# Cross attention's row maxima, one behind every tile across batch borders, and three weight pieces placed one tile later

## The chip, the cores and the metric

The kernel runs on all 8 cores of one Trainium2 chip. Each core computes 4 of the 32 sequences of one decoder layer, with its own copy of the weights, and the cores do not talk to each other. The metric is the device time in microseconds (us) of the slowest core; the median over several executions is given. A core has five engines that run their own instruction streams and meet at semaphores: TensorE (PE, matmuls), VectorE (DVE), ScalarE (ACT), GpSimd (POOL) and SyncE (SP, which here issues nearly all DMAs).

## The reference

One layer with a normalization behind each part: grouped self attention over 56 rows, cross attention over 1500 context rows with 8 heads, and a mixture of 8 experts (the best two per row) beside a shared expert.

```python
x = _layernorm(x + _L0_attn_ref(x, Wq, Wk, Wv, Wp, bp))
x = _layernorm(x + _L0_xattn_ref(x, ctx_768, Wq, Wk, Wv, Wo, bo))   # softmax(q k^T / 8) v, 8 heads, 1500 keys
x = _layernorm(x + _L0_ffn_ref(x, ...))                             # top-2 of 8 experts + shared expert
```

x is 32 x 56 x 128, ctx_768 is 32 x 1500 x 96. The softmax of the cross attention subtracts the maximum of each row; what follows is about where these maxima are computed.

## The kernel before, in words

The 4 sequences of a core are called batches, n = 0 to 3, and two of them form a pair (p = 0, 1) in the stages that are not cross attention. Everything is in one list, SCHEDULE, that `schedule()` writes out; every engine walks through this list in order and executes its own part of each item, so the list sets the order of the work on each engine. Between engines only semaphores order the work.

Float32 products are taken in parts: a "hi" part (rounded copy made by ACT) and a "lo" part (the rest, subtracted by POOL or DVE). So the context of a batch comes in three chunks of 500 rows, item ("ct", n, c): ACT copies ct_hi, POOL subtracts ct_lo; its values come in three parts, ("v", n, part): ACT v_hi, POOL v_lo. The expert weights come in nine pieces, ("w", i): ACT copies gu_hi or wd_hl, POOL subtracts (L1123, one operation of 128x768). Each of these items also makes SP issue the load that next uses the same buffer, once POOL has finished with it.

Cross attention of one batch runs over STEPS = 12 tiles of 125 keys. For tile (n, t) the list has, in this order:

- ("scores", n, t): three matmuls of 448 columns on PE (L643 to L645), keys by queries.
- behind every odd tile ("exp", n, u): ACT computes the exponential of two tiles twice (L831 to p_hi, L833 to p_whole).
- ("lo", n, u): DVE subtracts p_lo = p_whole - p_hi (L954, 125x896), three tiles behind the scores.
- ("max", n + 1, k): a matmul of the next batch's queries (rows r) with a chunk of its context on PE (L622, 112x500), then a reduction on DVE (L946, mx). There are MAXES = 12 of them per batch. PE may start number k only when DVE has finished number k - 2, since two PSUM banks (ps_a0, ps_a1) are used in turn.
- ("sums", n, t - 4): three matmuls (L658 to L660) that add the weighted values of a tile four steps back; at an even tile they wait for p_lo.

Behind the last of the 12 maxima DVE reduces them to a row (L949, negm). At tile (n, 10) stands ("mrow", n + 1): PE turns this row by four small matmuls (L566) and ACT copies it into the queries as an extra row, so that the scores of the next batch come out with the maximum already subtracted. mrow waits for negm, and everything behind it on PE waits with it. mrow 1, mrow 2 and mrow 3 below are the ones at tiles (0, 10), (1, 10) and (2, 10).

In the tiles of batch 0 the second pair's self attention is finished in between, in the "lane": S5 (transpose), S6 (projection), stats1 (DVE statistics, then two small POOL operations rstd, L1091 and L1093), x1 (DVE normalizes to x_ln, L926; POOL then makes x_rows), S7 (transpose of x_ln on PE, waits for x1; ACT copies), S8 in two halves (the cross queries, PE L556, copied to xq_hi by ACT) and xq_lo (DVE, L938). All lane items share one PSUM bank, so each waits until the one before it was read out. At tile (n, 4) ACT copies the finished sums of batch n - 1 ("save", u_s), and the sums of the next batch start over in that PSUM bank.

What decides where the maxima stand are two lines of the loop:

```python
first, count = sum(paces[n][:t]) + (0 if n else ahead), sum(paces[n][t:t + 1])
add(*(("max", n + 1, k) for k in range(first, first + count)))
```

The first three maxima of batch 1 stand ahead of the tile loop; the others of batch 1 stand at tiles (0, 2) to (0, 9), those of batch 2 at (1, 1) to (1, 8), and those of batch 3 at (2, 0) to (2, 8), one or two behind a tile.

Of the kernel before, what the change touches and what calls it, by code (L numbers as in the profile page):

```python
# [17 lines left out]
B = B_ALL // CORES  # L18
# [14 lines left out]
MAXES = ROWS * CHUNKS  # L33
# [27 lines left out]
def schedule():  # L61

    plan = []

    def add(*items):
        plan.extend(items)

    def groups(name, p, *gs):
        add(*((name, p, g) for g in gs))

    add(("fill", 9, 0), ("S0k", 0), ("k_low", 0), ("masks", 0), ("S0q", 0), ("q_low", 0), ("masks", 1), ("S0k", 1),
        ("S0q", 1), ("S1", 0, 0), ("S1", 0, 1), ("prod_qk", 0), ("S1", 0, 2), ("S1", 0, 3), ("ct", 0, 0), ("prod_qk", 1),  # L80
        ("qk_out", 0), ("S2", 0), ("k_low", 1), ("q_low", 1), ("prod_qk", 2), ("ct", 0, 1))
    groups("S3", 0, 0, 1, 2, 3)
    add(("S1", 1, 0))
    groups("S4", 0, 0, 1, 2, 3)
    add(("prod_qk", 3), ("qk_out", 1), ("O", 0), ("ct", 0, 2), ("S1", 1, 1), ("S5", 0), ("S1", 1, 2), ("S6", 0),
        ("stats1", 0), ("S1", 1, 3), ("prod_vo", 0), ("prod_vo", 1), ("vo_out", 0), ("x1", 0), ("S2", 1), ("S7", 0),
        ("v", 0, 0), ("S8", 0, 0), ("S3", 1, 0), ("max", 0, 0), ("max", 0, 1), ("S8", 0, 1), ("w", 0))

    between = {3: [("S3", 1, 1), ("xq_lo", 0, 0)], 4: [("v", 0, 1), ("S3", 1, 2)],
# [3 lines left out]
    for k in range(2, MAXES):  # L93
        add(("max", 0, k), *between.get(k, ()))
        if k in (2, 5, 6, 8, 9, 10):
            add(("fill", 1, 1))
    add(("mrow", 0), ("max", 1, 2), ("fill", 2, 2))

    ahead = 3
    paces = {0: (0, 0, 1, 1, 1, 1, 1, 1, 1, 2), 1: (0, 1, 2, 1, 2, 1, 2, 1, 2), 2: (1, 1, 2, 1, 2, 1, 2, 1, 1)}
    lane = {(n, 10): [("mrow", n + 1)] for n in range(B - 1)}
    lane |= {(0, 0): [("S5", 1)], (0, 2): [("S6", 1), ("stats1", 1)], (0, 4): [("x1", 1)], (0, 5): [("S7", 1)],
             (0, 7): [("S8", 1, 0)], (0, 9): [("xq_lo", 1, 0)],
             (1, 0): [("S8", 1, 1)], (1, 3): [("xq_lo", 1, 1)]}

    after = {(3, 0): [("Y", 0, 0)], (3, 1): [("Y", 0, 1)], (3, 2): [("Y", 0, 2), ("stats2", 0)], (3, 4): [("x2", 0)],
             (3, 5): [("X2T", 0)], (3, 7): [("logits", 0)], (3, 9): [("gate", 0, 0)], (3, 10): [("gate", 0, 1)],  # L110
             (3, 11): [("gate", 0, 2)]}
    weights = {(0, 0): 2, (0, 5): 3, (0, 9): 4, (1, 3): 5, (1, 8): 6, (2, 3): 7, (2, 7): 8}
    for n in range(B):
        for t in range(STEPS):
            add(("scores", n, t))
            if t == 4 and n:
                add(("save", n - 1))
            if t % 2:
                add(("exp", n, t // 2))
            add(*lane.get((n, t), ()))  # L120
            if (n, t) in weights:
                add(("w", weights[n, t]))
            if t % 2 and t >= 3:
# [12 lines left out]
            if t == 0 and 0 < n < B - 1:
                add(("ct", n + 1, 2))
            if (n, t) == (0, 2):
                add(("ct", 1, 2))
            if t in (6, 8) and n + 2 < B:  # L140
                add(("ct", n + 2, (6, 8).index(t)))
            if t == 11 and n + 1 < B:
                add(("v", n + 1, 0))
            if t in (1, 5) and n:
                add(("v", n, 1 + t // 5))


    def unit(m):
        for name, j in (("gu", m), ("hid", m), ("turn", m - 1), ("split", m - 1), ("down", m - 2)):
            if 0 <= j < PAIRS * UNITS:  # L150
                add((name, j))

    add(("lo", B - 1, USES - 1), ("sums", B - 1, 8), ("sums", B - 1, 9), ("gu", 0), ("gu", 1), ("sums", B - 1, 10),
        ("sums", B - 1, 11), ("hid", 0), ("hid", 1), ("save", B - 1), ("turn", 0), ("split", 0), ("gu", 2), ("hid", 2),
        ("Y", 1, 0), ("turn", 1), ("split", 1), ("Y", 1, 1), ("down", 0), ("Y", 1, 2), ("stats2", 1))
    between = {3: [("x2", 1)], 4: [("X2T", 1)], 5: [("logits", 1)], 7: [("gate", 1, 0)], 8: [("gate", 1, 1)],
               9: [("gate", 1, 2)], 10: [("early", 0)], 11: [("out", 0)], 12: [("put", 0)], 18: [("early", 1)]}
    for m in range(3, PAIRS * UNITS + 2):
        unit(m)
# [26 lines left out]
def bass_decoder_layer(nc, x_t, x_n, ctx_n, ctx_t, s_w, s_wp_t, s_bias, x_wqk, x_wvo, gate_w, w_all, consts, out):  # L186
    with ExitStack() as ctx:
        def sb(name, shape, dt=F32):
            return ctx.enter_context(nc.sbuf_tensor(name, shape, dt))
# [13 lines left out]
        def sems(names):  # L203
            return [sem(name) for name in names.split()]
# [57 lines left out]
        xq_lo = sb("xq_lo", [CX, B, XR], F32R)  # L262
# [51 lines left out]
        cthi_set, ctlo_set, vhi_set, vlo_set, negm_set, xq_hi_set, x2t_hi_set, u_set, ry_set, acc_set = sems(  # L314
            "cthi_set ctlo_set vhi_set vlo_set negm_set xq_hi_set x2t_hi_set u_set ry_set acc_set")
# [8 lines left out]
        def wait(eng, s, n):  # L324

            if n > 0:
                eng.wait_ge(s, n)
# [39 lines left out]

        def max_of(n, k):

            if n:  # L370
                return k % ROWS, k // ROWS
            return k // 6 * 2 + k % 2, k % 6 // 2

# [77 lines left out]
        def _(pe):  # L451
# [164 lines left out]
            def maxima(item, n, k):  # L616

                (r, chunk), s = max_of(n, k), n % 2
                pe.wait_ge(xq_hi_set, 1 if n == 0 and k < 6 else 2 * (n // 2 + 1))
                pe.wait_ge(cthi_set, CHUNKS * n + chunk + 1)  # L620
                wait(pe, a_max, MAXES * n + k - 1)
                mm(ps_a[k % 2][0:PT, 0:CHUNK], xq_hi[0:CX, n, r * PT:(r + 1) * PT],  # L622
                   ct_hi[0:CX, s, chunk * CHUNK:(chunk + 1) * CHUNK], start=True, stop=True).then_inc(a_full, 1)
# [89 lines left out]
            def fill(item, count, stage):  # L713
# [3 lines left out]
                for _ in range(count):  # L717
                    mm(ps_b[0][:, stage - 1, :] if stage else ps_a[0][:, :], warm[:, 0:128], warm[:, :], start=True, stop=True)  # L718

            stages = {"S0q": S0q, "S0k": S0k, "S1": S1, "S2": S2, "S3": S3, "S4": S4, "O": O, "S5": S5, "S6": S6, "S7": S7,  # L720
                      "S8": S8, "mrow": mrow, "Y": Y, "X2T": X2T, "logits": logits, "prod_qk": prod_qk,
                      "prod_vo": prod_vo, "max": maxima, "scores": scores, "sums": sums, "gu": gu, "turn": turn_hid,
                      "down": down, "fill": fill}
            pe.wait_ge(warm_set, 1)
# [145 lines left out]
        def _(dve):  # L870
# [339 lines left out]
```

## Time and profile before

| | us |
|---|---|
| median of 3 runs | 154.31 (154.28 to 154.41) |
| the profiled execution's own time | 153.13 |
| its span, first to last instruction, slowest core (6) | 151.3 |
| spans of the 8 cores | 150.5 to 151.3 |
| PE busy in the span | 135.2 (89%) |
| DVE busy | 106.4 (70%) |
| ACT busy | 91.2 (60%) |
| POOL busy | 68.8 (45%) |

The time of an execution is about 1.8 us above the span of its slowest core, since it holds what lies around the span. The rows are those of core 6. The tile loop of batches 0 to 2, which the change touches, runs from 37.8 us (first scores) to about 97 us. Matmuls are pipelined: a row's duration reaches past the start of the next matmul, so the step from one start to the next is what a matmul costs.

### The profile page before, as it was taken

Reading aid. Unit: us, or ns where it says so; the run is one execution under the profiler, and the core shown is the slowest. Engines: PE = TensorE matmul, PEld = TensorE weight load, DVE = VectorE, ACT = ScalarE, POOL = GpSimd, SP = SyncE. Lnnn points to the kernel's source line nnn. Section 1 sums busy time; section 2 is a strip of 40 time slices with the busy share of each in tenths; the row PEclk is TensorE's granted clock in tenths of the full one; section 3 lists DMA queues with packets and bytes.
Section 4 is the critical chain, followed back from the end, with each engine's and each line's share of the span. In section 5 each row is a group of like instructions: output and inputs, shape, how many; then the busy total and the mean of one; then the engine's idle time right before and its main releaser. Section 6 shows DMA issues by size and latency. Waiting matters only on the chain.

```text
span 151.3 us, 2216 instructions; the slowest of 8 cores (150.5 to 151.3 us)
## 1 busy us (share of the span) xinstructions
PE 135.2 (89%) x735; PEld 103.9 (69%) x735; DVE 106.4 (70%) x222; ACT 91.2 (60%) x164; POOL 68.8 (45%) x74
## 2 busy tenths in 40 slices
PE   6998987997979979988899999998999979999960
PEld 2865555554768858766788688886887758768840
DVE  0277373969498764899978986697477696798651
ACT  3555624854796759794967958759559424443420
POOL 8915353569499566455739475233620011301001
PEclk9999999999999999999999999999999999999998
DMA  4899951044732513105230003100000000000000
GB/s 121 177 225 177 204 161 45 0 116 159 185 112 55 156 49 104 51 0 157 102 105 0 0 0 104 53 0 0 0 0 0 4 0 2 2 0 9 11 0 15
DMA packets 4675, 10.07 MB, mean 67 GB/s; under 512 B 660, under 2 KB 2884, under 8 KB 4664
## 3 DMA queue, kind: packets, MB, share of 16 engines
q1 hardware_dynamic: 4520, 9.78, 24.8%
q10 hardware_dynamic: 144, 0.15, 0.4%
q8 instruction: 6, 0.10, 0.3%
q14 instruction: 5, 0.04, 0.1%
HBM read 9.81 MB, written 0.11 MB: 66 GB/s over the span
## 4 chain that ended last, share of the span: by engine, by line
PE 59%; DVE 28%; POOL 4%; issue 4%; ACT 3%; POOLq 0%; DVEq 0%
DVE mx L946 7%; PE ps_a L622 6%; DVE p_lo L954 6%; PE ps_u L658 5%; PE ps_u L659 5%; PE ps_u L660 5%; PE ps_b L644 4%; PE ps_b L643 4%; PE ps_b L645 4%; DVE r_ln L971 3%; PE ps_a L718 3%; PE ps_a L676 2%; PE ps_a L678 2%; PE ps_b L708 2%; PE ps_a L677 2%
## 5 line engine op out<-in xcount | busy, mean ns | idle before, releaser
L946 DVE TENSOR_REDUCE mx<-ps_a 112x1 f32<-112x500 f32 x48 | 31.2, 671 | 9.4 <-PE ps_a L622 9.0
L954 DVE TENSOR_TENSOR p_lo<-p_whole,p_hi 125x896 fp32r<-125x896 f32 x24 | 31.5, 1314 | 5.5 <-ACT p_whole L833 5.5
L831 ACT ACTIVATE p_hi<-ps_b 125x896 fp32r<-125x896 f32 x24 | 22.1, 920 | 17.7 <-PE ps_b L645 17.6
L833 ACT ACTIVATE p_whole<-ps_b 125x896 f32<-125x896 f32 x24 | 21.9, 914 | 0.0
L622 PE MATMUL ps_a<-ct_hi,xq_hi 96*112 96x500 f32 x48 | 19.4, 424 | 2.5 <-DVE mx L946 2.0
L1117 POOL TENSOR_TENSOR v_lo<-v_raw,v_hi 125x384 fp32r<-125x384 f32 x12 | 13.2, 1104 | 13.7 <-ACT v_hi L734 13.7
L658 PE MATMUL ps_u<-p_hi,v_hi 125*97 125x448 f32 x48 | 18.2, 380 | 0.7 <-DVE p_lo L954 0.7
L1111 POOL TENSOR_TENSOR ct_lo<-ct_raw,ct_hi 96x500 fp32r<-96x500 f32 x12 | 16.7, 1398 | 4.6 <-ACT ct_hi L734 4.6
L643 PE MATMUL ps_b<-xq_hi,ct_hi 97*125 97x448 f32 x48 | 18.0, 374 | 0.3 <-ACT p_whole L833 0.3
L1091 POOL TENSOR_TENSOR rstd<-mv,eps 112x1 f32<-112x1 f32 x6 | 2.8, 462 | 33.0 <-DVE mv L922 33.0
L644 PE MATMUL ps_b<-xq_lo,ct_hi 96*125 96x448 f32 x48 | 17.7, 368 | 0.0
L659 PE MATMUL ps_u<-p_lo,v_hi 125*97 125x448 f32 x48 | 17.6, 366 | 0.0
L660 PE MATMUL ps_u<-p_hi,v_lo 125*96 125x448 f32 x48 | 17.6, 366 | 0.0
L645 PE MATMUL ps_b<-xq_hi,ct_lo 96*125 96x448 f32 x48 | 17.5, 366 | 0.0
L1123 POOL TENSOR_TENSOR gu_lo<-w_raw,gu_hi 128x768 fp32r<-128x768 f32 x6 | 12.0, 1992 | 10.4 <-ACT gu_hi L734 10.4
L846 ACT ACTIVATE p_s<-ps_a 112x256 f32<-112x256 f32 x18 | 6.9, 385 | 12.9 <-PE ps_a L678 12.8
L622 PEld LDWEIGHTS ps_a<-ct_hi,xq_hi 96*112 96x112 f32 x48 | 8.3, 174 | 7.0 <-issue 5.7
L1123 POOL TENSOR_TENSOR wd_hl<-w_raw,wd_hl 128x768 fp32r<-128x768 f32 x3 | 7.9, 2643 | 7.6 <-ACT wd_hl L734 7.6
L1037 DVE SCALAR_TENSOR_TENSOR ct_raw<-ps_a,wt,p_s 112x256 f32<-112x256 f32 x16 | 7.7, 482 | 4.2 <-ACT p_s L846 3.9
L643 PEld LDWEIGHTS ps_b<-xq_hi,ct_hi 97*125 97x125 f32 x48 | 8.9, 186 | 2.6 <-issue 0.7
L644 PEld LDWEIGHTS ps_b<-xq_lo,ct_hi 96*125 96x125 f32 x48 | 9.0, 188 | 0.9
L645 PEld LDWEIGHTS ps_b<-xq_hi,ct_lo 96*125 96x125 f32 x48 | 9.0, 188 | 0.8
(224 smaller groups left out, 288.6 us busy)
## 6 DMA issues: line engine op xcount, KB each, us to landing
w_raw<-in_w_all SPq DMA_DIRECT2D x9, 384.0 KB, 3.4
ct_raw<-in_ctx_t SPq DMA_DIRECT2D x12, 187.5 KB, 5.9
v_raw<-in_ctx_n SPq DMA_DIRECT2D x4, 562.5 KB
p_whole<-in_x_wqk SPq DMA_DIRECT2D x1, 448.0 KB, 7.5
p_whole<-in_x_wvo SPq DMA_DIRECT2D x1, 448.0 KB, 9.8
cst<-in_consts SPq DMA_DIRECT2D x1, 180.0 KB, 3.3
sw<-in_s_w ACTq DMA_DIRECT2D x1, 145.5 KB, 3.2
xt<-in_x_t SPq DMA_DIRECT2D x1, 112.0 KB, 3.4
```

The costliest lines, as they stand in the source:

```text
L622: mm(ps_a[k % 2][0:PT, 0:CHUNK], xq_hi[0:CX, n, r * PT:(r + 1) * PT], ct_hi[0:CX, s, chunk * CHUNK:(chunk + 1) * CHUNK], start=True, stop= ...
L643: mm(dst, ct_hi[:, s, keys], xq_hi[:, n, :], start=True, stop=False)
L644: mm(dst, ct_hi[0:CX, s, keys], xq_lo[:, n, :], start=False, stop=False)
L645: ins = mm(dst, ct_lo[:, s, keys], xq_hi[0:CX, n, :], start=False, stop=True)
L658: mm(ps_u[0:CX + 1, 0:XR], v_hi[0:KT, s, t, :], hi, start=(t == 0), stop=False, skip_group_check=True)
L659: mm(ps_u[0:CX + 1, 0:XR], v_hi[0:KT, s, t, :], lo, start=False, stop=False, skip_group_check=True)
L660: ins = mm(ps_u[0:CX, 0:XR], v_lo[0:KT, s, t, :], hi, start=False, stop=(t == NT - 1), skip_group_check=True)
L831: act_f(p_hi[use % 3][0:KT, :, :], src, ACT.Exp, scale=X_SCALE)
L833: act_f(p_raw[use % 2][0:KT, :, :], src, ACT.Exp, scale=X_SCALE).then_inc(exp_raw, 1)
L946: reduce(mx[:, r, chunk:chunk + 1], ps_a[k % 2][0:PT, 0:CHUNK], AX.X, ALU.max).then_inc(a_max, 1)
L954: tt(p_lo[use % 3][0:KT, :, :], p_raw[use % 2][0:KT, :, :], bits(p_hi[use % 3][0:KT, :, :]), ALU.subtract).then_inc(plo_set, 1)
L1123: ptt(lo, w_source(i), bits(hi), ALU.subtract).then_inc(w_pool, 1)
```

## The change

The list is built with the same items in another order; no item is added or dropped, and the order of SP's DMAs does not change. Three things move:

- The maxima of batches 1 to 3 form one sequence, of which the first three still stand ahead of the loop. From tile (0, 1) on one stands behind every tile, with no pause at a batch's end: max (2, 0) and (2, 1) stand at tiles (0, 10) and (0, 11), max (3, 0) and (3, 1) at (1, 10) and (1, 11). The last of a batch stands at (n, 9), the tile before mrow.
- For that, batch 2 takes its maxima in the order that needs only the first half of its queries for the first six, S8's second half moves from (1, 0) to (0, 11), and xq_lo's halves move a tile forward. x1 moves from (0, 4) to behind the lo of (0, 3).
- Weight piece 2 moves from (0, 0) to (0, 2), behind stats1; pieces 5 and 7 move from tile 3 to tile 4, behind save; piece 8 moves from (2, 7) to (2, 8).

```diff
-    ahead = 3
-    paces = {0: (0, 0, 1, 1, 1, 1, 1, 1, 1, 2), 1: (0, 1, 2, 1, 2, 1, 2, 1, 2), 2: (1, 1, 2, 1, 2, 1, 2, 1, 1)}
+    maxes = [(n, k) for n in range(1, B) for k in range(MAXES)][3:]
     lane = {(n, 10): [("mrow", n + 1)] for n in range(B - 1)}
-    lane |= {(0, 0): [("S5", 1)], (0, 2): [("S6", 1), ("stats1", 1)], (0, 4): [("x1", 1)], (0, 5): [("S7", 1)],
-             (0, 7): [("S8", 1, 0)], (0, 9): [("xq_lo", 1, 0)],
-             (1, 0): [("S8", 1, 1)], (1, 3): [("xq_lo", 1, 1)]}
-
-    after = {(3, 0): [("Y", 0, 0)], (3, 1): [("Y", 0, 1)], (3, 2): [("Y", 0, 2), ("stats2", 0)], (3, 4): [("x2", 0)],
+    lane |= {(0, 0): [("S5", 1)], (0, 2): [("S6", 1), ("stats1", 1)], (0, 5): [("S7", 1)],
+             (0, 7): [("S8", 1, 0)], (0, 8): [("xq_lo", 1, 0)],
+             (0, 11): [("S8", 1, 1)], (1, 2): [("xq_lo", 1, 1)]}
+
+    after = {(0, 3): [("x1", 1)], (3, 0): [("Y", 0, 0)], (3, 1): [("Y", 0, 1)], (3, 2): [("Y", 0, 2), ("stats2", 0)], (3, 4): [("x2", 0)],
...
-    weights = {(0, 0): 2, (0, 5): 3, (0, 9): 4, (1, 3): 5, (1, 8): 6, (2, 3): 7, (2, 7): 8}
+    weights = {(0, 2): 2, (0, 5): 3, (0, 9): 4, (1, 4): 5, (1, 8): 6, (2, 4): 7, (2, 8): 8}
...
-            if n + 1 < B:
-                first, count = sum(paces[n][:t]) + (0 if n else ahead), sum(paces[n][t:t + 1])
-                add(*(("max", n + 1, k) for k in range(first, first + count)))
+            if t or n:
+                add(*(("max", *m) for m in maxes[:1]))
+                del maxes[:1]
...
-            if n:
+            if n % 2:
                 return k % ROWS, k // ROWS
             return k // 6 * 2 + k % 2, k % 6 // 2
...
-                pe.wait_ge(xq_hi_set, 1 if n == 0 and k < 6 else 2 * (n // 2 + 1))
+                pe.wait_ge(xq_hi_set, 2 * (n // 2) + (1 if n % 2 == 0 and k < 6 else 2))
```

Line numbers of the changed kernel are one lower behind the list. On VectorE around mrow 2, tiles (1, 7) to (1, 11), the list before puts the maxima in twos and threes between the p_lo (L954), and the row negm of batch 2 ahead of the p_lo of tiles (1, 6) and (1, 7):

```order
L954 TENSOR_TENSOR p_lo2<-p_whole,p_hi2 125x896
L946 TENSOR_REDUCE mx<-ps_a1 112x1
L946 TENSOR_REDUCE mx<-ps_a0 112x1
L946 TENSOR_REDUCE mx<-ps_a1 112x1
L949 TENSOR_REDUCE negm<-mx 112x4
L954 TENSOR_TENSOR p_lo0<-p_whole,p_hi0 125x896
L954 TENSOR_TENSOR p_lo1<-p_whole,p_hi1 125x896
```

In the changed list the same tiles read:

```order
L953 TENSOR_TENSOR p_lo2<-p_whole,p_hi2 125x896
L945 TENSOR_REDUCE mx<-ps_a1 112x1
L945 TENSOR_REDUCE mx<-ps_a0 112x1
L953 TENSOR_TENSOR p_lo0<-p_whole,p_hi0 125x896
L945 TENSOR_REDUCE mx<-ps_a1 112x1
L948 TENSOR_REDUCE negm<-mx 112x4
L945 TENSOR_REDUCE mx<-ps_a0 112x1
L953 TENSOR_TENSOR p_lo1<-p_whole,p_hi1 125x896
```

There are two maxima between two p_lo everywhere now; negm stands behind the p_lo of tiles (1, 6) and (1, 7) instead of ahead of it, and the first maximum of batch 3 follows at once. On TensorE at the same place, from tile (1, 8)'s maxima to mrow 2 (L566), the list before has:

```order
L622 MATMUL ps_a0<-ct_hi,xq_hi 112x500
L622 MATMUL ps_a1<-ct_hi,xq_hi 112x500
L658 MATMUL ps_u<-p_hi2,v_hi 97x448
L659 MATMUL ps_u<-p_lo2,v_hi 97x448
L660 MATMUL ps_u<-p_hi2,v_lo 96x448
L643 MATMUL ps_b0<-xq_hi,ct_hi 125x448
L644 MATMUL ps_b0<-xq_lo,ct_hi 125x448
L645 MATMUL ps_b0<-xq_hi,ct_lo 125x448
L658 MATMUL ps_u<-p_hi2,v_hi 97x448
...
L566 MATMUL side<-ident_r,negm 97x112 x4
L658 MATMUL ps_u<-p_hi0,v_hi 97x448
```

and the changed one, from tile (1, 9)'s maximum:

```order
L621 MATMUL ps_a1<-ct_hi,xq_hi 112x500
L657 MATMUL ps_u<-p_hi2,v_hi 97x448
L658 MATMUL ps_u<-p_lo2,v_hi 97x448
L659 MATMUL ps_u<-p_hi2,v_lo 96x448
L642 MATMUL ps_b1<-xq_hi,ct_hi 125x448
L643 MATMUL ps_b1<-xq_lo,ct_hi 125x448
L644 MATMUL ps_b1<-xq_hi,ct_lo 125x448
L565 MATMUL side<-ident_r,negm 97x112 x4
L621 MATMUL ps_a0<-ct_hi,xq_hi 112x500
L657 MATMUL ps_u<-p_hi0,v_hi 97x448
```

Six matmuls stand between the last maximum and mrow now, where there were twelve, and one maximum of the following batch stands behind mrow. On GpSimd between tiles (0, 0) and (0, 5) the list before has weight piece 2 ahead of the second pair's rstd:

```order
L1123 TENSOR_TENSOR gu_lo<-w_raw,gu_hi 128x768
L1091 TENSOR_TENSOR rstd1<-mv1,eps 112x1
L1093 TENSOR_TENSOR rstd1<-rstd1,nhalf 112x1
L1111 TENSOR_TENSOR ct_lo<-ct_raw,ct_hi 96x500
L1106 TENSOR_TENSOR x_rows1<-x_ln1,bias2 112x128
```

and the changed one behind it:

```order
L1090 TENSOR_TENSOR rstd1<-mv1,eps 112x1
L1092 TENSOR_TENSOR rstd1<-rstd1,nhalf 112x1
L1122 TENSOR_TENSOR gu_lo<-w_raw,gu_hi 128x768
L1110 TENSOR_TENSOR ct_lo<-ct_raw,ct_hi 96x500
L1105 TENSOR_TENSOR x_rows1<-x_ln1,bias2 112x128
```

## Rows read from the trace of the kernel before

**Rows 1.** Stretches: PE, PEld, DVE, ACT, POOL busy us; clock; DMA share; GB/s.
```profile
37.80:54.40 16.60, 14.56 (x74) 11.70 (x72) 13.12 (x21) 12.83 (x19) 11.24 (x9) 1.00 0.47 127
54.40:74.60 20.20, 19.07 (x96) 15.65 (x97) 15.60 (x20) 15.26 (x23) 11.88 (x8) 1.00 0.24 74
74.60:93.90 19.30, 18.22 (x90) 14.99 (x89) 16.39 (x20) 14.53 (x21) 11.83 (x8) 1.00 0.13 39
```

**Rows 2.** Timeline of PE, rows with a wait: start, duration, [idle before, releaser].
```profile
41.71 0.44 PE L643 MATMUL ps_b<-xq_hi,ct_hi 97*125 97x448 f32 x1 [0.27 <-ACT p_whole L833]
...
44.10 0.29 PE L547 MATMUL side<-cst,x_ln 112*128 112x112 f32 x1 [0.70 <-DVE x_ln L926]
...
54.46 0.52 PE L566 MATMUL side<-ident_r,negm 112*97 112x112 f32 x4 [1.13 <-DVE negm L949]
...
64.71 0.45 PE L622 MATMUL ps_a<-ct_hi,xq_hi 96*112 96x500 f32 x1 [0.43 <-DVE mx L946]
...
68.70 0.45 PE L622 MATMUL ps_a<-ct_hi,xq_hi 96*112 96x500 f32 x1 [0.64 <-DVE mx L946]
...
75.80 0.44 PE L658 MATMUL ps_u<-p_hi,v_hi 125*97 125x448 f32 x1 [0.73 <-DVE p_lo L954]
...
85.12 0.45 PE L622 MATMUL ps_a<-ct_hi,xq_hi 96*112 96x500 f32 x1 [0.36 <-DVE mx L946]
```

**Rows 3.** Timeline of PE: mrow 2, two maxima a tile apart, mrow 3.
```profile
74.60 0.47 PE L566 MATMUL side<-ident_r,negm 112*97 112x112 f32 x4
...
89.76 0.39 PE L622 MATMUL ps_a<-ct_hi,xq_hi 96*112 96x500 f32 x1
...
91.21 0.39 PE L622 MATMUL ps_a<-ct_hi,xq_hi 96*112 96x500 f32 x1
...
93.89 0.47 PE L566 MATMUL side<-ident_r,negm 112*97 112x112 f32 x4
```

**Rows 4.** Timeline of DVE in the tile loop.
```profile
43.55 0.41 DVE L926 TENSOR_SCALAR x_ln<-side,mv,rstd 112x128 f32<-112x128 f32 x1
...
54.15 0.17 DVE L949 TENSOR_REDUCE negm<-mx 112x4 fp32r<-112x12 f32 x1
...
65.79 2.17 DVE L954 TENSOR_TENSOR p_lo<-p_whole,p_hi 125x896 fp32r<-125x896 f32 x1
...
73.47 4.34 DVE L954 TENSOR_TENSOR p_lo<-p_whole,p_hi 125x896 fp32r<-125x896 f32 x2
78.82 0.68 DVE L946 TENSOR_REDUCE mx<-ps_a 112x1 f32<-112x500 f32 x1 [1.01 <-PE ps_a L622]
79.42 1.08 DVE L954 TENSOR_TENSOR p_lo<-p_whole,p_hi 125x896 fp32r<-125x896 f32 x1
...
86.20 1.08 DVE L954 TENSOR_TENSOR p_lo<-p_whole,p_hi 125x896 fp32r<-125x896 f32 x1
...
91.64 0.68 DVE L946 TENSOR_REDUCE mx<-ps_a 112x1 f32<-112x500 f32 x1 [0.20 <-PE ps_a L622]
```

**Rows 5.** Timeline of POOL in the tile loop.
```profile
41.81 1.06 POOL L1091 TENSOR_TENSOR rstd<-mv,eps 112x1 f32<-112x1 f32 x1
...
65.17 1.84 POOL L1123 TENSOR_TENSOR gu_lo<-w_raw,gu_hi 128x768 fp32r<-128x768 f32 x1 [2.52 <-ACT gu_hi L734]
...
72.94 1.86 POOL L1123 TENSOR_TENSOR wd_hl<-w_raw,wd_hl 128x768 fp32r<-128x768 f32 x1 [2.77 <-ACT wd_hl L734]
...
85.66 3.35 POOL L1123 TENSOR_TENSOR wd_hl<-w_raw,wd_hl 128x768 fp32r<-128x768 f32 x1 [2.22 <-ACT wd_hl L734]
88.96 0.94 POOL L1117 TENSOR_TENSOR v_lo<-v_raw,v_hi 125x384 fp32r<-125x384 f32 x1
```

**Rows 6.** Timeline of ACT: exp (1, 3)'s first half and weight piece 6.
```profile
70.40 0.92 ACT L831 ACTIVATE p_hi<-ps_b 125x896 fp32r<-125x896 f32 x1 [1.96 <-PE ps_b L645]
...
72.02 0.85 ACT L734 ACTIVATE wd_hl<-w_raw 128x768 fp32r<-128x768 f32 x1
```

**Rows 7.** The stretch in which the values of batch 3 are loaded; columns as in rows 1.
```profile
90.00:96.00 6.00, 6.00 (x33) 5.16 (x32) 4.66 (x6) 5.02 (x7) 2.72 (x1) 1.00 0.28 99
```

## The prediction

> **What bounds the kernel now.** I read first the table of stretches, cut at the three mrow, because the change only moves work between the first scores and Y of batch 3. In all three stretches TensorE is the busiest engine and its granted clock is 1.00; yet its records leave 2.0, 1.1 and 1.1 us empty [rows 1]. ACT has 12.8, 15.3 and 14.5 us of work there, DVE 13.1 to 16.4 with its waits for others inside. So the stage is PE's, and what an edit here can win is PE's lost time. Behind the loop nothing changes but the start.
>
> Then I read PE's timeline for where that time goes. Seven rows have a wait [rows 2], and this is the whole list between 37.8 and 97 us. A matmul's record is .37 to .39 us long, while the step to the next is 1.45/7 = .21 (two maxima stand one tile, seven matmuls, apart: 91.21 - 89.76 [rows 3]), so each wait costs about .16 more than the idle shown:
>
> - up to mrow 1: .43 for the first exp, .86 for S7 (x_ln late), 1.29 for mrow itself (negm late); 2.58 together
> - mrow 1 to mrow 2: .59 and .80 for a maximum whose bank DVE has not read; 1.39
> - mrow 2 to mrow 3: .89 for p_lo behind mrow 2, .52 for a maximum; 1.41
>
> Sum 5.4 us. As a cross-check, mrow 2 to mrow 3 took 93.89 - 74.60 = 19.29 [rows 3], so 17.9 without waits.
>
> Last I read why DVE is late. Alone a maximum costs .60 (78.82 to the next start 79.42) and a p_lo 1.08, about 1.0 to the next start. But p_lo took 2.17 at 65.79 and 4.34 for two at 73.47 [rows 4], each time while POOL was in a weight split that had begun earlier, at 65.17 and 72.94 [rows 5]: 65.17 + 1.84 = 67.0, and p_lo then needs its 1.0 to 67.96. So p_lo and POOL's splits exclude each other, and the later waits for the earlier one's end.
>
> **The change part by part.** No instruction is added, so PE's work is the same, and the sum is which of the seven waits goes and what new one comes.
>
> *Even pace, batches 1 and 2.* PE asks for maximum k two tiles, 2.9 us, after k - 2. DVE's share in two tiles is 2 x .60 + 1.0 = 2.2 alone, and DVE starts a maximum .43 after PE (91.21 to 91.64 [rows 3, 4]). So DVE may be 2.9 - .43 - .60 = 1.9 us late before PE notices; one whole wait for a weight split (1.84) fits. Before, three maxima in a row with a 2.17 p_lo did not fit. The .59, .80 and .52 go: gain 1.9; at least 1.4 if pieces 5 and 7 make one maximum late again.
>
> *mrow 2 and mrow 3.* Let M be PE's start of the maximum at (n, 8). PE reaches mrow at M + 2.9 (two tiles). DVE: that maximum M + .43 to 1.03, p_lo to 2.03, the last maximum to 2.63, and mrow .31 after negm's start (54.15 to 54.46 [rows 2, 4]): M + 2.94. It just fits, where before DVE took negm ahead of the p_lo and PE then lost .89 to this p_lo. That .89 goes too, since p_lo now stands ahead. The condition is that POOL's weight split at (n, 8), pieces 6 and 8, comes behind p_lo. ACT starts exp at 70.40, copies the piece at 72.02 and POOL starts at 72.94 [rows 5, 6], 2.54 after exp; exp starts when the scores of (n, 7) end, 1.26 before M (a tile less the last record's overhang: 1.45 - .19). So POOL is ready at M + 1.28, DVE at M + 1.03: DVE leads by .25. For piece 6, I also find the ct split of (1, 6) still ahead on POOL, which can hold p_lo .25. I charge .1 to each mrow; the bounds are 0 and 2.1 (a lost race: p_lo from M + 3.1 to 4.1, maximum to 4.7, mrow at M + 5.0).
>
> Who wins when the two are close? In two of three rows the one that began first [rows 4, 5]; but piece 7 started at 85.66, .5 ahead of p_lo at 86.20, and yet p_lo took its plain 1.08 and the split 3.35. By the two rows a DVE late by more than .25 loses both races, 4.2 us, so that case has a chance of its own below; by the third DVE could be .5 late and still win. I give the lead of .25 no more credit than it has.
>
> A rule of the Trainium skill speaks against the change here: "SBUF — State Buffer", section "Who interferes with whom", says that a VectorE instruction with two SBUF inputs and a GpSimd instruction that reads SBUF exclude each other for the whole instruction, and that whoever issues first blocks the other. The rows at 65.17 and 72.94 agree with it, the one at 85.66 does not; by it alone the forecast keeps its sum only while DVE is in time.
>
> *Up to mrow 1.* ACT no longer copies piece 2 ahead of exp (0, 0), and a maximum (.23) now stands ahead of PE's need: the .43 goes. S7 does not come earlier: x1 stands behind p_lo (0, 0) as before, S6 is .23 later, and POOL's rstd either runs ahead of this p_lo or waits for it, as it did at 41.81 (1.06 us [rows 5]); I get x_ln at 43.4 to 43.9 against 43.55 [rows 4], with one maximum more done before it (.23). New is a wait behind S7: the maximum at (0, 5) needs one that DVE has behind x1, .3 to .4 us; and piece 2 now stands ahead of p_lo (0, 1) on POOL, .3 to .5. At mrow 1 only one maximum follows p_lo instead of two, which takes .6 out of the 1.29, and xq_lo a tile earlier leaves p_lo at the mercy of POOL's ct split for up to .4. Sum: .43 + .23 - .35 - .4 + .5 = .4; bounds 0 and 1.05.
>
> *S8's second half at (0, 11)* needs mrow 1's copy off the bank: PE comes 1.8 us after mrow 1's start (.36 for mrow, a maximum, six matmuls), and the copy is done 1.1 after it if ACT is free (piece 4 was copied just before); it costs nothing, .5 without that cover. *save ahead of pieces 5 and 7*: sums restart at (n, 5) only behind save, and with the piece behind it save comes .75 earlier on ACT, just in time by my times (.1 to spare); the piece's old place would now cost .6. *DMA*: SP's order is unchanged. Weight and context loads have many us to spare. The values of batch 3 are asked for when POOL's split at 88.96 ends and move until 96 (99 GB/s over 6 us is their 562 KB [rows 5, 7]), 6.1 us; ACT now wants them 6.3 us after the split, so this is hidden with little to spare, and a late load first eats ACT's slack (3 to 4 us per batch).
>
> **Sum.** .4 up to mrow 1; 1.39 - .1 between mrow 1 and 2; 1.41 - .1 to mrow 3. That is 3.0 us; from there to the end the same work in the same order. The profiled execution took 153.13 (span 151.3), so 150.1 in its terms; the median of the runs is 1.18 above it, so I predict 154.31 - 3.0 = 151.3.
>
> **The rivals.** (a) One race lost: POOL's piece 6 or 8 goes ahead of p_lo, mrow comes 2.1 late, 153.4. For: a lead of .25 with DVE's lag uncertain by about as much. Against: by my times DVE has caught up at both places, and the cores' traces agree within .05 us, so a race is not a matter of chance. (b) Both lost, the first always winning as in two rows of three: 3.0 - 4.2 = 1.2 slower, 155.5. It decides from DVE being .25 late at M. (c) The change doesn't do what it says, because DVE with its port waits becomes the bound: DVE was busy 16.4 of 19.3 [rows 1], and if it needs that 19.3 at an even pace too, the time stays 154.3. Against: 12 maxima and 6 p_lo alone are 12 x .60 + 6 x 1.0 = 13.2, and the other 3 us are mostly waits for POOL. (d) Every term gains its upper bound: 1.05 + 1.39 + 1.41, 150.5.
>
> **Chances.** My forecast .60, one race lost .17, both .08, nothing gained .08, more gained .07. The forecast alone has 150.5 to 152.4 (0 to 1.05, 1.0 to 1.4 and 1.0 to 1.4 us gained). The range leaves out (b) and the far ends of the others: 150.3 to 153.5. A difference of .2%, .3 us, is about what can be told from none: faster .84, same .06, slower .10.
>
> **What would show it.** PE's wait rows for L946 gone from batches 1 and 2; mrow 2 about 18.8 and mrow 3 about 17.9 us behind the mrow before; no p_lo wait behind mrow 2; mrow 1 still waiting about .6; a short new wait of PE on mx between S7 and S8. The forecast is wrong if L1122 on POOL starts ahead of the p_lo at (1, 8) or (2, 8), with a wait of 2 us at mrow; or if save or the lane's bank holds PE behind mrow 1.

## The result and the profile after

The changed kernel takes 152.72 us (median of 12 executions, 151.75 to 154.2) against 154.29 for the kernel before beside it. The ratio is 0.9901, 95% interval 0.9877 to 0.9925: 1.5 us faster, where 3.0 were forecast. Some lists of executions in this document hold ones in which a die was disturbed; the ratios leave these out, so ratios are what is compared.

The profiled execution took 152.36. The spans and clocks come first (us from first to last instruction, mean granted clock of TensorE):

```profile
core 0: 150.0 us, clock 0.982
core 1: 150.4 us, clock 0.977
core 2: 148.9 us, clock 0.992
core 3: 150.3 us, clock 0.978
core 4: 148.8 us, clock 0.987
core 5: 150.6 us, clock 0.997
core 6: 150.0 us, clock 0.982
core 7: 150.5 us, clock 0.977
```

Three kinds of core are mixed here: cores 2 and 4 near 148.9, the cores with a mean clock of .977 to .982 near 150.0 to 150.5, and core 5, the slowest, with the best clock of all. So I read core 2 for what the new order does by itself, and the others for what was added to it. Before, the profiled cores lay within .8 us, and core 2 ended at 151.3.

**Core 2, the order alone.** Stretches cut at its mrow, columns as in [rows 1]:

```profile
37.80:54.40 16.60, 14.64 (x75) 11.69 (x73) 13.71 (x20) 12.51 (x19) 12.76 (x8) 1.00 0.41 118
54.40:73.30 18.90, 18.87 (x96) 15.64 (x97) 15.99 (x20) 15.95 (x24) 13.65 (x9) 1.00 0.25 74
73.30:91.40 18.10, 18.08 (x88) 14.93 (x89) 14.98 (x19) 14.35 (x21) 12.00 (x8) 1.00 0.18 53
```

In the second and third stretch PE's records leave .03 and .02 us empty, where they left 1.1 in each [rows 1]. In the first they still leave 2.0. PE's timeline names what is left (the three mrow and every row with a wait):

```profile
44.32 0.29 PE L546 MATMUL side<-cst,x_ln 112*128 112x112 f32 x1 [1.06 <-DVE x_ln L925]
44.91 0.45 PE L621 MATMUL ps_a<-ct_hi,xq_hi 96*112 96x500 f32 x1 [0.30 <-DVE mx L945]
...
54.38 0.52 PE L565 MATMUL side<-ident_r,negm 112*97 112x112 f32 x4 [0.60 <-DVE negm L948]
...
73.32 0.52 PE L565 MATMUL side<-ident_r,negm 112*97 112x112 f32 x4
...
91.40 0.52 PE L565 MATMUL side<-ident_r,negm 112*97 112x112 f32 x4
```

The waits on mx in batches 1 and 2 and the p_lo wait behind mrow 2 [rows 2] are gone. mrow 1 is at 54.38 instead of 54.46, mrow 2 comes 18.94 behind it instead of 20.14, mrow 3 18.08 behind mrow 2 instead of 19.29 [rows 2, 3]: gains of .08, 1.20 and 1.21, in sum 2.5. The core ends at 148.9, 2.4 below its 151.3 of before.

**Core 5, the values of batch 2.** Its mrow 2 is at 73.30, but mrow 3 at 93.14, 19.84 later, with the clock at full speed. ACT's timeline on core 5 and PE's row that follows from it:

```profile
80.04 0.53 ACT L733 ACTIVATE v_hi<-v_raw 125x384 fp32r<-125x384 f32 x1 [2.96 <-DMA v_raw<-in_ctx_n]
```

```profile
82.82 0.44 PE L642 MATMUL ps_b<-xq_hi,ct_hi 97*125 97x448 f32 x1 [0.86 <-POOL ct_lo L1110]
```

ACT stands 2.96 us for the load, the exponential behind it on ACT and the context split behind it on POOL are late, PE waits once more at 85.27 (.28, for the copy of the sums), and in all it loses 1.76 us against core 2 (19.84 - 18.08). Core 2 wants the same piece at 77.00 and finds it there; before, core 6 wanted it at 78.91 (ACT, in this order):

```profile
77.00 0.53 ACT L733 ACTIVATE v_hi<-v_raw 125x384 fp32r<-125x384 f32 x1
```

```profile
78.91 0.53 ACT L734 ACTIVATE v_hi<-v_raw 125x384 fp32r<-125x384 f32 x1
```

The load was asked for when POOL had split the last third of batch 1's values (SP's timeline: start, duration, transfer), first in the changed kernel on core 5, then before on core 6:

```profile
70.22 0.26 SPq L410 DMA_DIRECT2D v_raw<-in_ctx_n  x1
```

```profile
68.98 0.26 SPq L411 DMA_DIRECT2D v_raw<-in_ctx_n  x1
```

Before, ACT wanted the values at 78.91, 9.93 us behind the request. Now it wants them at 77.00, 6.8 behind. Both ends moved: PE's gain brings ACT there 1.9 sooner, and the request goes out 1.2 later, since POOL's split of the last third begins .3 later and takes 1.91 us where it took .93. POOL before on core 6, then POOL and DVE in the changed kernel on core 2:

```profile
68.03 0.93 POOL L1117 TENSOR_TENSOR v_lo<-v_raw,v_hi 125x384 fp32r<-125x384 f32 x1 [1.01 <-ACT v_hi L734]
```

```profile
66.01 2.33 POOL L1122 TENSOR_TENSOR gu_lo<-w_raw,gu_hi 128x768 fp32r<-128x768 f32 x1 [2.51 <-ACT gu_hi L733]
68.30 1.91 POOL L1116 TENSOR_TENSOR v_lo<-v_raw,v_hi 125x384 fp32r<-125x384 f32 x1
```

```profile
68.33 1.08 DVE L953 TENSOR_TENSOR p_lo<-p_whole,p_hi 125x896 fp32r<-125x896 f32 x1
```

On core 5 the load took 9.8 us (70.22 to 80.04). Five of the eight cores show such a wait on ACT, of .79 to 2.96 us; on the four besides core 5 mrow 3 comes at most 18.55 behind mrow 2, so there PE loses at most .47.

**The other cores, the clock.** Core 1 in one-us windows, columns as in [rows 1]:

```profile
22.00:23.00 1.00, 0.65 (x5) 0.39 (x4) 0.56 (x3) 0.59 (x1) 0.52 (x1) 1.00 0.45 116
23.00:24.00 1.00, 0.45 (x2) 0.33 (x3) 0.49 (x1) 0.26 (x1) 0.45 (x1) 0.93 0.31 103
24.00:25.00 1.00, 1.00 (x6) 1.00 (x7) 0.00 (x0) 0.52 (x1) 0.09 (x1) 0.50 0.37 132
25.00:26.00 1.00, 1.00 (x6) 0.71 (x4) 0.00 (x0) 0.36 (x1) 0.84 (x1) 0.50 0.30 102
26.00:27.00 1.00, 1.00 (x3) 0.66 (x3) 0.00 (x0) 0.72 (x2) 0.00 (x0) 0.50 0.09 32
27.00:28.00 1.00, 1.00 (x10) 0.86 (x9) 0.97 (x2) 0.00 (x0) 0.00 (x0) 0.86 0.01 4
```

Behind a thin stretch of PE the granted clock goes to .50 (1.2 GHz) for some 3.4 us, which costs the core about 1.1 to 1.25 us: mrow 0 is at 37.81 on core 1 and at 36.67 on core 2. Cores 1, 3 and 7 fell there, in code that the change does not touch. Cores 0 and 6 fell at 45 to 49 us, behind PE's standstill at S7, a place where no core of the two profiles of the kernel before fell.

### The profile page after: what moved, and what is told of

It is laid out like the page before. It is cut to its first block, busy times and chain, and to the rows that moved or that the text cites. A ratio compares the mean times of both kernels' runs of the same rounds, so it can differ in the third digit from the quotient of the medians.

```text
span 150.6 us, 2216 instructions; the slowest of 8 cores (148.8 to 150.6 us)
## 1 busy us (share of the span) xinstructions
PE 135.4 (90%) x735; PEld 103.5 (69%) x735; DVE 104.8 (70%) x222; ACT 90.9 (60%) x164; POOL 72.2 (48%) x74
## 4 chain that ended last, share of the span: by engine, by line
PE 52%; DVE 22%; DMA 7%; ACT 6%; POOL 6%; issue 5%; POOLq 0%; DVEq 0%; ACTq 0%
DMA v_raw<-in_ctx_n 7%; PE ps_a L621 4%; PE ps_u L657 4%; DVE mx L945 4%; PE ps_u L659 4%; PE ps_u L658 4%; DVE r_ln L970 3%; PE ps_b L642 3%; PE ps_b L643 3%; PE ps_b L644 3%; DVE p_lo L953 3%; PE ps_a L717 3%; PE ps_a L675 2%; PE ps_a L677 2%; PE ps_b L707 2%
## 5 line engine op out<-in xcount | busy, mean ns | idle before, releaser
L953 DVE TENSOR_TENSOR p_lo<-p_whole,p_hi 125x896 fp32r<-125x896 f32 x24 | 30.1, 1253 | 4.4 <-ACT p_whole L832 4.4
L1116 POOL TENSOR_TENSOR v_lo<-v_raw,v_hi 125x384 fp32r<-125x384 f32 x12 | 17.1, 1424 | 15.7 <-ACT v_hi L733 15.7
L621 PE MATMUL ps_a<-ct_hi,xq_hi 96*112 96x500 f32 x48 | 20.3, 427 | 1.5 <-DVE mx L945 1.0
L1110 POOL TENSOR_TENSOR ct_lo<-ct_raw,ct_hi 96x500 fp32r<-96x500 f32 x12 | 18.1, 1518 | 4.6 <-ACT ct_hi L733 4.6
L657 PE MATMUL ps_u<-p_hi,v_hi 125*97 125x448 f32 x48 | 18.2, 378 | 0.3 <-ACT u_s L733 0.3
L1122 POOL TENSOR_TENSOR gu_lo<-w_raw,gu_hi 128x768 fp32r<-128x768 f32 x6 | 11.4, 1907 | 6.1 <-ACT gu_hi L733 6.1
L658 PEld LDWEIGHTS ps_u<-p_lo,v_hi 125*97 125x97 f32 x48 | 7.9, 164 | 2.1
```

The source lines that it names most:

```text
L657: mm(ps_u[0:CX + 1, 0:XR], v_hi[0:KT, s, t, :], hi, start=(t == 0), stop=False, skip_group_check=True)
L658: mm(ps_u[0:CX + 1, 0:XR], v_hi[0:KT, s, t, :], lo, start=False, stop=False, skip_group_check=True)
L953: tt(p_lo[use % 3][0:KT, :, :], p_raw[use % 2][0:KT, :, :], bits(p_hi[use % 3][0:KT, :, :]), ALU.subtract).then_inc(plo_set, 1)
L1110: ptt(ct_lo[:, s, cols], ct_raw[0:CX, c, :], bits(ct_hi[0:CX, s, cols]), ALU.subtract)\
```

## The experiments

**1. The kernel before once more**, unchanged: is its usual 154.3 the 153.1 of its profile plus something?

> The kernel before once more, unchanged, for its cores. Theory: the trace of before shown ahead (153.13 us) had no core on which PE's granted clock fell in the middle, and its usual 154.3 us holds one such fall on at least one core; so the cores of the timed executions lie at 150.5 to 151.3 us, with one or more about 1.2 us above. Rival: the usual 154.3 us is one in which all cores are about 1.2 us longer; then no core stands out.

Ratio 1.0002 (0.9955 to 1.0049). Of the kernel before, in executions that took 154.15 to 154.63, at least one core is at 152.3 to 152.8 with a mean clock near .982; in those of 153.08 to 153.24 no core is, and the slowest stands at 151.3 to 151.5. So the 1.18 us between median and profile go with a lower clock on some core, not on all. Where it falls can't be read here, since neither profile of this kernel holds such a fall; experiment 11 asks that.

**2. The values in three parts.** SP asks for each third of the next batch's values (batches 2 and 3) when POOL has split the same third of this one:

```diff
-                elif item[0] == "v" and item[2] == 2 and item[1] + 1 < B:
-                    load_v(item[1] + 1)
+                elif item[0] == "v" and item[1] and item[1] + 1 < B:
+                    load_part(item[1] + 1, item[2])
...
```

> The change, with the context values of batches 2 and 3 loaded in three parts, each as soon as POOL has split the same part of the batch before. Theory: the values of batch 2 were late by up to 3 us for ACT and cost PE up to 1.8 us on some cores; now no wait of ACT for v_raw stands behind batch 1 on any core, mrow 2 to mrow 3 is 18.1 us on all, and the time falls by .3 to .6 us against the change, to 152.2 to 152.4, since a core whose clock fell still ends last. Rival (the clock alone sets the time): the waits go and the time stays within .2 of the change's 152.7.

151.98 us (151.78 to 152.88), ratio 0.9866 (0.9832 to 0.9901). No ACT wait for the values is left, and mrow 3 comes 18.07 to 18.11 behind mrow 2 on all eight cores. The late values cost the changed kernel .74 us by the medians and .54 by the ratios (.9901 - .9866). The two intervals overlap, so the price is known only as some .5 to .75, at or a little above what was expected, and not the 1.76 of the profiled core 5, since in the executions without lateness a core with a fallen clock ends last.

**3. x1 ahead of p_lo (0, 0).** x1 and one maximum go in front of this p_lo (of tiles (0, 0) and (0, 1)), piece 2 and the third context chunk of batch 1 to (0, 4):

```diff
-    after = {(0, 3): [("x1", 1)], (3, 0): [("Y", 0, 0)], ...
+    after = {(3, 0): [("Y", 0, 0)], ...
-    weights = {(0, 2): 2, ...
+    weights = {(0, 4): 2, ...
...
+            if (n, t) == (0, 3):
+                add(("x1", 1), ("max", *maxes.pop(0)))
...
```

> The change, with x1 and one maximum ahead of p_lo of tile (0, 1), and weight piece 2 and the context chunk (1, 2) put at tile (0, 4), so that POOL's port is free for rstd. Theory: in the changed kernel rstd (L1090) took 1.53 us because p_lo had the port; here it takes .19, x_ln starts about 42.5 instead of 43.76, S7 at 43.05 instead of 44.31, and mrow 1 comes about .5 us earlier; since PE's long standstill at S7 is gone, the clock falls at 45 us on no core, and the time is about 152.0 to 152.3. Rival (DVE's work up to there is the bound, not its order): S7 comes earlier but the maximum behind it or p_lo takes the time back, and mrow 1 and the time are the same as in the change.

153.43 us, ratio 0.998 (0.9942 to 1.0017): the gain in time is lost. S7 no longer waits (x_ln at 42.07 instead of 43.77), yet mrow 1 comes 18.3 behind mrow 0 instead of 17.71, and waits .66 for negm; mrow 2 and mrow 3 keep their 18.9 and 18.0 to 18.2, but for cores 5 and 7, whose values are late. POOL's timeline has no gap from 44.3 to 54.8, and DVE's p_lo pay for it, on core 2:

```profile
44.57 2.57 DVE L955 TENSOR_TENSOR p_lo<-p_whole,p_hi 125x896 fp32r<-125x896 f32 x1
...
48.23 2.76 DVE L955 TENSOR_TENSOR p_lo<-p_whole,p_hi 125x896 fp32r<-125x896 f32 x1
```

So an early S7 doesn't bring mrow 1 forward when DVE's p_lo pay for it: the rival's mechanism, with a price of .6 at mrow 1 where it had none. The pieces on POOL moved as well, so this is not S7's lateness taken away by itself.

**4. Work for PE at S7.** Four matmuls on zeros ahead of S7 of the second pair; nothing is computed with them:

```diff
-             (0, 5): [("S7", 1)],
+             (0, 5): [("fill", 4, 3), ("S7", 1)],
...
```

> The change, with four matmuls on zeros (128x512, no use for their result) ahead of S7, which run inside PE's 1.06 us wait there. Theory of the clock: PE's standstill at S7 is what makes the granted clock fall to half at 45 to 49 us on some cores; with the fills none falls there, and the time is .2 to .5 us below the change (152.2 to 152.5), less if the fall at 24 to 27 us or late values end last as often. Rival (the fall has nothing to do with the standstill): as many cores fall at 45 to 49 us as in the change, two of eight, and the time stays at 152.7.

152.86 us, ratio 0.9904 (0.9869 to 0.9939), and no core falls at 45 to 49 any more. Core 0 of the changed kernel, then of this one:

```profile
43.00:44.00 1.00, 0.00 (x1) 0.00 (x0) 0.50 (x2) 1.00 (x3) 1.00 (x2) 1.00 0.03 8
44.00:45.00 1.00, 0.64 (x3) 0.49 (x4) 1.00 (x3) 1.00 (x2) 1.00 (x1) 1.00 0.00 0
45.00:46.00 1.00, 1.00 (x6) 0.73 (x5) 1.00 (x2) 1.00 (x3) 1.00 (x2) 0.73 0.00 0
46.00:47.00 1.00, 1.00 (x4) 0.86 (x3) 0.78 (x2) 0.87 (x2) 1.00 (x1) 0.50 0.59 141
```

```profile
43.00:44.00 1.00, 0.90 (x5) 0.19 (x2) 0.49 (x2) 1.00 (x3) 1.00 (x2) 1.00 0.03 8
44.00:45.00 1.00, 0.64 (x3) 0.48 (x4) 1.00 (x2) 1.00 (x2) 1.00 (x1) 1.00 0.00 0
45.00:46.00 1.00, 1.00 (x7) 0.79 (x6) 1.00 (x2) 1.00 (x3) 1.00 (x2) 1.00 0.05 16
46.00:47.00 1.00, 1.00 (x6) 0.86 (x5) 0.79 (x2) 0.89 (x2) 1.00 (x1) 1.00 0.62 104
```

None of eight against two of eight would not decide it. But over all profiles 4 of 16 cores fall there with PE waiting about 1.06 us at S7 (the changed kernel and experiment 2), none of 24 with these matmuls (experiments 4, 9 and 10), and none of 24 where piece 2 is back and the wait is about .92 (experiments 5, 7 and 8). So the fall follows the standstill. The time stays, against the theory: a core with the fall at 24, or with late values, ends last anyway.

**5. The maxima alone**, the pieces at their old places:

```diff
-    weights = {(0, 2): 2, (0, 5): 3, (0, 9): 4, (1, 4): 5, (1, 8): 6, (2, 4): 7, (2, 8): 8}
+    weights = {(0, 0): 2, (0, 5): 3, (0, 9): 4, (1, 3): 5, (1, 8): 6, (2, 3): 7, (2, 7): 8}
```

> The changed kernel with the weight pieces at their old places: 2 at (0, 0), 5 and 7 at tile 3 ahead of save, 8 at (2, 7). By the prediction's terms the old places cost now: .4 up to mrow 1 (the first exp waits for piece 2's copy again, mrow 1 about 18.1 behind mrow 0 instead of 17.7), .6 in each of the next two stretches because sums restart behind a later save (mrow 2 at 19.5, mrow 3 at 18.7 behind the mrow before instead of 18.9 and 18.1), so 1.6 more than the changed kernel: about 154.3. Rival: the pieces' places hardly matter. Piece 2 at its old place is off GpSimd before the crowded stretch 43 to 53 us, piece 3 then begins nearer to its old 46.2 and takes less from p_lo, and mrow 1 comes 17.3 to 17.7 behind mrow 0; save has slack after all, and mrow 2 and 3 stay within .2 of 18.9 and 18.1: 152.3 to 152.9.

152.84 us, ratio 0.9909 (0.9885 to 0.9934): the same as the whole change. Both theories are half right. mrow 2 comes 19.5 and mrow 3 18.75 behind the mrow before, the forecast .6 each; PE waits for the copy of the sums behind piece 5, on core 2:

```profile
65.53 0.42 PE L657 MATMUL ps_u<-p_hi,v_hi 125*97 125x448 f32 x1 [0.43 <-ACT u_s L733]
```

But mrow 1 comes 17.34 behind mrow 0, .37 sooner than with the piece moved, and the first exp has no wait here either: the maxima alone take that wait away. And with PE slower by .6 the values are wanted later; only two cores wait for them, .24 and .30 us.

**6. The pieces alone**, old maxima with the new table of pieces.

> The kernel before with the new places of the weight pieces alone. By the prediction the maxima carry nearly all of the gain, and the pieces give the .43 of the first exp's wait at most: mrow 1 about 17.5 to 17.8 behind mrow 0, mrow 2 20.1 and mrow 3 19.3 behind the mrow before, time 153.9 to 154.4. Rival: the pieces' places carry half of the gain, since they decide which p_lo loses its port to a split: mrow 2 or mrow 3 comes .5 or more sooner, time 153.5 or less.

155.89 us, ratio 1.0123 (1.0087 to 1.0159): slower, neither theory. The first exp has no wait, so moving piece 2 alone takes it away too; yet mrow 1 comes 18.7 behind mrow 0 (17.78 before) with a wait of 1.61 us, and behind this standstill the clock of every core falls at 55 to 58 us; mrow 2 comes 21.0 to 21.1 behind. mrow 3 comes 19.05 behind that, .24 sooner than before. Core 2:

```profile
55.00:56.00 1.00, 0.00 (x0) 0.00 (x0) 1.00 (x2) 0.69 (x1) 0.24 (x1) 1.00 0.65 188
...
59.00:60.00 1.00, 1.00 (x4) 0.91 (x3) 0.00 (x0) 1.00 (x2) 0.00 (x0) 0.50 0.83 292
```

**7. Piece 2 back to (0, 0), alone**, in the changed kernel:

> The changed kernel with weight piece 2 alone put back to (0, 0). If that piece's new place is what the stretch up to mrow 1 pays for (17.71 us there, 17.34 in the kernel with all old places), mrow 1 comes 17.3 to 17.4 behind mrow 0 while mrow 2 and mrow 3 stay 18.9 and 18.1 behind the mrow before, on cores whose values are in time. The time falls by about as much, .2 to .4, to 152.3 to 152.6, since the late values of batch 2 stay. Rival: what is won up to mrow 1 is given back before mrow 2, as with piece 3 at (0, 7): mrow 2 at 19.2 or more, time 152.6 to 152.9.

mrow 1 comes 17.34 to 17.36 behind mrow 0 on all cores, mrow 2 18.92 to 18.94 behind that and mrow 3 18.0 to 18.1, but 19.73 on core 5, which waits for its values. The stages are as the first theory has them. The .2 to .4 that it gave the time are not shown: the ratio, 0.9887 (0.979 to 0.9985), does not tell it from the changed kernel. The values are asked for and wanted .37 sooner alike, counted from mrow 0, seven cores wait for them, and core 5, whose clock also fell at 24, still ends last, at 151.3. PE waits .20 for negm at mrow 1 instead of .60, and DVE's p_lo of tiles (0, 4) and (0, 5), first here and then in the changed kernel, says why:

```profile
47.98 1.35 DVE L953 TENSOR_TENSOR p_lo<-p_whole,p_hi 125x896 fp32r<-125x896 f32 x1
```

```profile
48.06 2.69 DVE L953 TENSOR_TENSOR p_lo<-p_whole,p_hi 125x896 fp32r<-125x896 f32 x1
```

The split of piece 3 on POOL began at 46.55 here and was nearly through; in the changed kernel, crowded by piece 2, it began just ahead of p_lo:

```profile
47.97 1.83 POOL L1122 TENSOR_TENSOR gu_lo<-w_raw,gu_hi 128x768 fp32r<-128x768 f32 x1
```

**8. Piece 2 back and piece 3 later**, at (0, 7), with the values in three parts.

> The kernel with the values loaded in three parts, with piece 2 back at (0, 0) and piece 3 two tiles later, at (0, 7). If the stretch up to mrow 1 lost its expected gain because GpSimd, crowded by piece 2, begins piece 3 just ahead of a p_lo (47.97 against 48.06 in the changed kernel, p_lo 2.69 us instead of 1.1), then this p_lo takes about 1.1 here, mrow 1 comes 17.1 to 17.4 behind mrow 0 instead of 17.7, and the time is .3 to .6 below the 151.98 of the three parts. Rival: piece 3 only takes the port from another p_lo, or S7's lateness sets the stretch: mrow 1 at 17.6 to 17.9, time 151.8 to 152.3.

151.99 us, ratio 0.9869 (0.984 to 0.9899), the time of experiment 2. mrow 1 comes 17.34 behind mrow 0, but mrow 2 19.40 behind that instead of 18.9: .37 won and .47 given back, with a wait of PE for p_lo at 58.7 us (.33). mrow 1 came as in the theory; the rival was right that another p_lo pays, and on the time.

**9. Values in three parts, work for PE at three thin places**: experiments 2 and 4, and three matmuls on zeros in the first pair.

```diff
-        ... ("S2", 1), ("S7", 0), ("v", 0, 0), ("S8", 0, 0), ...
+        ... ("S2", 1), ("fill", 1, 0), ("S7", 0), ("v", 0, 0), ("fill", 2, 0), ("S8", 0, 0), ...
...
```

> The kernel with the values loaded in three parts, with four matmuls on zeros ahead of S7 of the second pair, one ahead of S7 of the first and two ahead of S8 of the first: nothing is computed with them. If a core's clock falls because TensorE stands almost still at 22 to 24 and at 43 to 45 us, no core falls at 24 or at 45 any more, and the time comes down to that of cores without a fall: 150.7 to 151.3. Rival: the slowest core then is one with a fall elsewhere, or the matmuls on zeros themselves make S7 and S8 late: 151.8 to 152.3.

151.51 us (150.84 to 153.66), ratio 0.979 (0.9764 to 0.9817). In its profile no core falls at 24 or 45. The median lies between theory and rival: in two of the six executions one core has a mean clock of .966 and ends last, and in the profiled one core 4 ends last, at 150.0 with the clock at .997; it is 1 us late already at mrow 0, why is open.

**10. The same with piece 2 back at (0, 0).**

> The kernel with the values in three parts and the seven matmuls on zeros, with piece 2 back at (0, 0). By the same theory mrow 1 comes 17.3 to 17.4 behind mrow 0, the other stretches 18.9 and 18.1, cores end at 148.4 to 148.7 and the time is 150.4 to 150.9, below every kernel so far. Rival: given back before mrow 2, or a clock fall on some core sets the time: 150.9 to 151.6.

150.71 us (150.42 to 153.67), ratio 0.9747 (0.9678 to 0.9817), below both kernels: 2.5% less than before. In its profile seven cores end at 148.2 to 148.8 and one, which fell at 13 us, at 151.5; on all of them mrow 1 comes 17.33 to 17.36, mrow 2 18.92 to 18.95 and mrow 3 18.1 behind the mrow before.

**11. The kernel before with the three matmuls on zeros** of experiment 9.

> The kernel before with three matmuls on zeros, one ahead of S7 and two ahead of S8 of the first pair; nothing is computed with them. If the usual 154.3 of the kernel before is 153.1 plus one clock fall on some core, and the fall follows TensorE's thin stretch at 22 to 24 us, no core falls there and the time is 153.0 to 153.4. Rival: the falls of the kernel before come from other places, or cost the slowest core nothing: 154.0 to 154.4, with cores at a mean clock of .982 as before.

153.31 us, ratio 0.9929 (0.9899 to 0.996). Three matmuls that compute nothing win 1.1 us in a kernel that PE bounds, and in its profile no core's clock falls ahead of the last four us. So the 1.18 us of experiment 1 are a fall behind the thin stretch at 22 to 24 us.

## Why the prediction was half right

**The books.** Against 3.0 forecast, the order alone gives 2.3 to 2.5, by core 2's stages and by whole executions: the kernel before without falls takes 153.3 (experiment 11), the new order without falls and without late values 150.84 to 150.96 in experiment 9's two best. The late values then take some .5 to .75 back (experiment 2). The fall of the clock is in the usual executions of both kernels and so cancels, although the changed kernel has one more place for it: with the falls and with the values in time it is 151.98 against 154.29 (ratio .9866), 2.1 to 2.3 less. The measured 152.72 lies outside the 150.5 to 152.4 that the text gave its own mechanism. It lies in the whole range because that reaches to the rivals, of which none came true; that much was luck.

**mrow 1 to 2 and 2 to 3: right, .1 each too much.** 1.29 and 1.31 were forecast, 1.20 and 1.21 came. I put 17.9 us for a stretch without waits; without any it took 18.08. The races at (1, 8) and (2, 8), on which two rivals stood, went to DVE: its p_lo there took 1.15 and 1.08 against 2.60 and 2.52 for POOL's pieces 6 and 8, on core 2.

```profile
71.23 1.15 DVE L953 TENSOR_TENSOR p_lo<-p_whole,p_hi 125x896 fp32r<-125x896 f32 x1
...
89.39 1.08 DVE L953 TENSOR_TENSOR p_lo<-p_whole,p_hi 125x896 fp32r<-125x896 f32 x1
```

```profile
71.49 2.60 POOL L1122 TENSOR_TENSOR wd_hl<-w_raw,wd_hl 128x768 fp32r<-128x768 f32 x1
...
89.64 2.52 POOL L1122 TENSOR_TENSOR wd_hl<-w_raw,wd_hl 128x768 fp32r<-128x768 f32 x1 [1.29 <-ACT wd_hl L733]
```

The lead was .26 and .25, as the text had it (.25), and both mrow stand without a wait.

**Up to mrow 1: failed, .08 instead of .4.** With .16 added per wait as in the text: the first exp's .43 went, and mrow's wait fell from 1.29 to .76; but S7's wait grew from .86 to 1.22 and the new one behind it costs .46. The sum is .43 + .53 - .36 - .46 = .14. Two steps missed. The first is the .43: the text counted it as gained and in the same breath had x_ln come no sooner. S7 waits for x_ln, so what PE wins ahead of it is waited away there (x_ln came at 43.77, inside the 43.4 to 43.9, and PE, freed of its exp wait, stood there earlier). The same holds at the end of the stretch: in every run and on every core PE still waits for negm at mrow 1 (.20 to 1.62), so DVE's way to negm sets mrow 1, not the sum of PE's waits. The second is where piece 2 would be felt. The text charged it to p_lo (0, 1), of tiles (0, 2) and (0, 3); it was felt at the next one, since it pushed piece 3 in front of the p_lo at 48.06. Experiment 7 puts the price of that move at .37, and the gain expected of it (no copy by ACT ahead of the first exp) comes without it as well (experiment 5).

**save: right.** At the old places it costs the .6 at each of mrow 2 and 3 (experiment 5).

**Transfers: the step that failed most.** "Weight and context loads have many us to spare" held: neither ACT nor POOL waits for one. The values of batch 3 were costed, with 6.3 us for a 6.1 us load; they came .21 to .93 late for ACT on five cores. The same load for batch 2 was not costed. Its allowance was 9.93 us before and 6.8 after, and 6.1 us from one load [rows 7] was taken for its length, while this load took from under 6.8 to 9.8 us on the eight cores of one execution. The text let a late load eat ACT's slack of 3 to 4 us per batch first; of ACT's 2.96 us on core 5 the slack took 1.2, and PE lost 1.76.

**The base.** The text subtracted from a median 1.18 above the profile without knowing what the 1.18 was. It is one clock fall on some core (experiments 1 and 11). That it stayed in the changed kernel was luck; had the change filled PE's thin stretch, the same subtraction would have been 1.1 off.

**The port.** The lead decided as hoped, but by start order alone the account fails. The changed kernel has the split of values above (POOL 68.30, DVE 68.33, and POOL waited), and on core 2:

```profile
41.56 1.53 POOL L1090 TENSOR_TENSOR rstd<-mv,eps 112x1 f32<-112x1 f32 x1 [3.78 <-DVE mv L921]
```

```profile
41.96 1.08 DVE L953 TENSOR_TENSOR p_lo<-p_whole,p_hi 125x896 fp32r<-125x896 f32 x1
```

rstd takes .19 when nothing is in its way (41.20 in experiment 3). Here it began .40 ahead of p_lo and yet waited it out, as POOL's piece at 85.66 did before [rows 4, 5]. The Trainium skill, "SBUF — State Buffer", section "Who interferes with whom", says that the two exclude each other for the whole instruction, and that the one that issues first blocks the other. The trace agrees with the exclusion (1.53 for .19, 2.69 for 1.08); on who goes first the rows at 41.56, 68.30 and 85.66 go against it if issue is read as the start that the profile shows.

## What to carry to other kernels

When an edit makes one engine punctual, list every load behind it with two times, asked and wanted, and work out both anew: here the request moved 1.2 us later and the use 1.9 us earlier, and a load that nobody looked at ate a fifth to a third of the gain. Undo each half of a combined change by itself: by experiments 5 and 7 the maxima won 1.6 us on a core by itself, pieces 5, 7 and 8 another 1.2, and piece 2 lost .37; yet in the time the pieces won nothing (ratio .9909 without their moves, .9901 with them), while the faster PE found the values late on five cores instead of two. A wait that lies ahead of another engine's result is no gain until that result comes sooner. Before subtracting from a median, find what separates it from the profiled execution; a few matmuls on zeros in a thin stretch tell whether it is the clock.

## What the runs showed of the hardware

- The clock of one core falls to 1.2 GHz for about 3.4 us behind a thin stretch of PE: .65 and .45 busy in the two us from 22 on core 1, .00 and .64 in those from 43 on core 0. Core 2 kept its clock in the same execution through .67 and .44 at the first place and through .26 and .38 at the second. So in the same code one core falls and another does not.
- A 562 KB load that some cores had within 6.8 us took 9.8 on core 5, in the same execution. What slowed it is open; from 72 to 74 us core 5's DMA engines moved 28 and 32 GB/s, those of core 2 120 and 129.
- What decides which of POOL and DVE goes first is open. In three rows shown POOL began first and waited (41.56, 68.30, and 85.66 before, the last with a lead of .54); at 47.97 it began .09 us ahead of p_lo and went through in its plain 1.83, and so it did at 48.21 in experiment 3, .02 ahead of the p_lo of 2.76. The lead by the profile's starts does not decide it. No experiment separated the two by itself.
